# The last map but one turned by VectorE and a DMA round trip, and the last operations of GpSimd and VectorE in another order

**Profiler page.** How to read it: one execution, slowest core, us unless ns; L and a number is a source line. 1 busy time by engine, 2 the same in 40 slices (tenths; PEclk the granted TensorE clock), 3 DMA queues, 4 the chain that set the end, 5 groups by cost and what they waited for, 6 DMA issues and landing times.

```text
span 371.6 us, 8369 instructions; the slowest of 8 cores (367.4 to 371.8 us)
## 1 busy us (share of the span) xinstructions
PE 355.5 (96%) x2753; PEld 338.5 (91%) x2753; DVE 284.0 (76%) x567; ACT 240.3 (65%) x378; POOL 158.3 (43%) x141
## 2 busy tenths in 40 slices
PE   7799999997999999999999999999999999999991
PEld 6689898997999999999999999999999999999991
DVE  3776874695788788788877878788878878898755
ACT  5597866754857666675858566685766667475511
POOL 1335514545533445555343455543334555331442
PEclk9899999999999999999999999999999999999997
DMA  6300016146182645538184443718354562713112
GB/s 173 122 4 0 2 59 145 26 144 141 71 240 90 193 109 180 143 123 218 59 228 113 162 125 135 205 59 244 96 186 117 170 155 113 171 75 97 59 57 114
DMA packets 28555, 45.75 MB, mean 123 GB/s; under 512 B 3424, under 2 KB 20704, under 8 KB 28512
## 3 DMA queue, kind: packets, MB, share of 16 engines
q1 hardware_dynamic: 28368, 44.96, 41.6%
q10 hardware_dynamic: 144, 0.26, 0.2%
HBM read 26.07 MB, written 19.14 MB: 122 GB/s over the span
## 4 chain that ended last, share of the span: by engine, by line
PE 86%; DVE 4%; issue 4%; DMA 2%; ACT 2%; POOL 0%; POOLq 0%; DVEq 0%; SPq 0%; ACTq 0%
PE att_ps L893 55%; PE score_ps L851 15%; PE turn_ps L882 4%; PE turn_ps L884 4%; PE turn_ps L883 4%; DMA x_sb<-x 2%; DVE neg_max L602 1%; PE score_ps L836 1%; ACT probs L476 1%; PE turn_ps L866 1%; PE turn_ps L867 1%; PE turn_ps L868 1%; DVE y_sb L687 0%; DVE last_stats L702 0%; DVE queries L581 0%
## 5 line engine op out<-in xcount | busy, mean ns | idle before, releaser
L893 PEld LDWEIGHTS att_ps<-values,probs 128*128 128x128 f32 x2048 | 247.9, 191 | 10.9 <-issue 0.6
L893 PE MATMUL att_ps<-values,probs 128*128 128x129 f32 x2048 | 249.7, 274 | 0.2 <-POOL values L358 0.2
L476 ACT ACTIVATE probs<-score_ps,neg_max 128x1024 f32<-128x1024 f32 x128 | 142.6, 1114 | 94.7 <-DVE neg_max L602 94.3
L602 DVE TENSOR_REDUCE neg_max<-score_ps 128x1 f32<-128x1024 f32 x128 | 155.8, 1217 | 30.1 <-PE score_ps L851 28.6
L851 PE MATMUL score_ps<-queries 96*128 96x512 f32 x256 | 86.5, 420 | 4.1 <-ACT probs L476 2.3
L365 POOL TENSOR_TENSOR y_sb<-y_sb,x_sb 128x1024 f32<-128x1024 f32 x15 | 35.4, 2363 | 80.5 <-ACT y_sb L486 79.6
L335 POOL TENSOR_TENSOR x_lo<-x_sb,x_hi 128x1024 fp32r<-128x1024 f32 x15 | 35.4, 2360 | 68.9 <-ACT x_hi L433 63.1
L342 POOL TENSOR_TENSOR vt<-vt,value_bias 128x512 f32<-128x512 f32 x32 | 40.9, 1278 | 21.4 <-ACT vt L445 21.4
L851 PEld LDWEIGHTS score_ps<-queries 96*128 96x128 f32 x256 | 40.0, 191 | 5.7 <-issue 5.3
L655 DVE SCALAR_TENSOR_TENSOR pre<-att_ps,col_inv,vt 128x128 f32<-128x128 f32 x128 | 37.7, 345 | 6.4 <-DVE col_inv L646 2.9
L358 POOL TENSOR_TENSOR values<-vt,values 128x256 f32<-128x256 f32 (+1 forms) x45 | 33.6, 760 | 8.6 <-DVE values L636 8.6
(11 more groups left out here) (82 smaller groups left out, 209.6 us busy)
## 6 DMA issues: line engine op xcount, KB each, us to landing
x_sb<-x SPq DMA_DIRECT2D x15, 512.0 KB, 5.3
out<-y_sb SPq DMA_DIRECT2D x15, 512.0 KB, 2.6
shuffle<-squares SPq DMA_DIRECT2D x14, 512.0 KB, 3.4
shuffled<-shuffle SPq DMA_DIRECT2D x56, 128.0 KB, 3.6
q_stage<-q_shuffle SPq DMA_DIRECT2D x39, 128.0 KB, 3.6
queries<-q_shuffle SPq DMA_DIRECT2D x39, 128.0 KB, 3.8
q_shuffle<-q_parts SPq DMA_DIRECT2D x13, 256.0 KB, 3.2
x_sb<-x SPq DMA_DIRECT2D x2, 256.0 KB, 2.9
```

What stands on the lines that cost most here:

```text
L476: act.activation(to, score, ACT.Exp, bias=neg_max[:, p, k:k + 1], accum_out=row_sum[:, p, k:k + 1]).then_inc(exp_done, 1)
L602: dve.tensor_reduce(neg_max[:, b % 2, k:k + 1], score_ps[:, k % 2, :], AX.X, ALU.max, negate=True).then_inc(max_done, 1)
L893: done = pe.matmul(att_ps[:, (b * NO + g) % 2, at:at + VW], probs[:, b % 2, i, j * P:(j + 1) * P], values[:, b % 2, i, :], start=(i == 0 a ...
```

**Starting point.**

- time, median of 3 runs: 375.44 us (373.03 to 375.72)
- profiled execution: time, span of its slowest core: 373.53 us, 371.8 us
- spans of the 8 cores: 367.4 to 371.8 us
- granted TensorE clock of the cores: 0.988 to 0.997 of full speed
- busy: TensorE, VectorE, ScalarE, GpSimd: 96%, 76%, 65%, 43%
- ReLU from `shuffled` (L486), one: 1.14 us
- of map 14: aggregate, epsilon (L675, L677), starts: 357.77, 358.08 us
- first statistics of the last map (L702): 0.56 us
- last normalisation (L687), start: 367.77 us
- DMA of 512 KB, issue to landing: store, `shuffle` write: 2.6, 3.4 us

**Reference program.**

```python
x_q = jnp.einsum('dc,bcn->bnd', wq, x)          # 32 query channels, keys from the same weights
energy = jnp.einsum('bnd,bdm->bnm', x_q, x_k)   # 1024 x 1024 for each map
attn = softmax(energy, axis=-1)
attn = attn / (1e-9 + attn.sum(axis=1, keepdims=True))
x_v = einsum('dc,bcn->bdn', adj, x) + bv
x_r = einsum('bdn,bnm->bdm', x_v, attn)
t = einsum('dc,bcn->bdn', adj, x - x_r) + bt
t = (t - bn_mean) * rsqrt(bn_var + 1e-5) * gamma + beta
x1 = x + relu(t)
out = layernorm(x + x1)                          # over the 1024 points
```

**Change tried.** Map 14 takes the same way as maps 0 to 13. TensorE's `turn` and its semaphore are gone; the ReLU of map 14 reads `shuffled`. GpSimd's power for map 14 comes after the first two residual adds of the last map. On VectorE the second and third group of the last map come ahead of the statistics of map 14, and the normalisation of map 14 comes after the variance of the last map.

```diff
@@ sync
             for b in range(LAST):
-                if b < SHUFFLED:
-                    save_squares(b)
+                save_squares(b)
...
-                if b < SHUFFLED:
-                    load_shuffled(b)
+                load_shuffled(b)
@@ gpsimd
             root(LAST - 2)
             add_residual(LAST - 1)
-            root(LAST - 1)
             add_last_residual(0)
             add_last_residual(1)
+            root(LAST - 1)
             root(LAST)
@@ scalar, relu(b)
-                if b < SHUFFLED:
-
-                    act.wait_ge(shuffle_loaded[p], 16 * QUADS * (b // 2 + 1))
-                    act.activation(y_sb[:, p, :].rearrange("p (k q a) -> p q k a", k=NB, q=QUADS),
-                                   shuffled[:, p, :, :, :], ACT.Relu, bias=bn_shift[:, 0:1]).then_inc(relu_done, 1)
-                else:
-                    act.wait_ge(turned, 1)
-                    act.activation(y_sb[:, p, :], turn_ps[:, :], ACT.Relu,
-                                   bias=bn_shift[:, 0:1]).then_inc(relu_done, 1)
+                act.wait_ge(shuffle_loaded[p], 16 * QUADS * (b // 2 + 1))
+                act.activation(y_sb[:, p, :].rearrange("p (k q a) -> p q k a", k=NB, q=QUADS),
+                               shuffled[:, p, :, :, :], ACT.Relu, bias=bn_shift[:, 0:1]).then_inc(relu_done, 1)
@@ vector
             combine(LAST - 1, 2)
+            turn_squares(LAST - 1)
             statistics(LAST - 2)
             aggregate(LAST - 2)
             normalise(LAST - 2, slice(0, N), norm_done)
             combine(LAST, 0)
+            combine(LAST, 1)
+            combine(LAST, 2)
             statistics(LAST - 1)
             aggregate(LAST - 1)
-            combine(LAST, 1)
-            combine(LAST, 2)
-            normalise(LAST - 1, slice(0, N), norm_done)
             last_statistics(0)
             combine(LAST, 3)
             last_statistics(1)
...
             last_statistics(3)
             dve.wait_ge(last_stats_done, NL)
             variance(LAST, last_stats[:, :, :])
+            normalise(LAST - 1, slice(0, N), norm_done)
             for cols in HALVES:
                 normalise(LAST, cols, last_norm)
@@ tensor
             for k in range(NB):
                 attend(LAST, k)
-                if k == 1:
-                    turn(LAST - 1)
```

More of the change, by code:

```diff
@@ L61, in attention_kernel @@
     RUN = N // QUADS
-    SHUFFLED = LAST - 1
     PROJECTED = 3
@@ L174, in attention_kernel @@
         shuffle_loaded = [sem(f"shuffle_loaded{i}") for i in range(2)]
-        turned = sem("turned")
         relu_done = sem("relu_done")
@@ L648, in combine @@
                 if g == 0 and b >= 1:
[L650 to L653, removed]
+                    dve.wait_ge(squares_done, b)
                 for j in range(lo, hi):
@@ L935, in attend @@
                     attend_block(b, i, c)
[L937 to L943, removed]
             def turn_last(g):
```

**Effect.** The kernel now needs 0.87% more time.

The changed kernel took 378.42 us (median of 8 runs), the kernel before 375.36 us (8 runs). The ratio is 1.0087, with a 95% interval of 1.0060 to 1.0114: slower by 3.3 us, between 2.3 and 4.3. The profiled execution took 378.45 us; its slowest core, core 2, has a span of 376.9 us.

What follows compares the result with a forecast made beforehand. The prediction saw the end of the run as a race between TensorE's last-map sums and map 14's remaining work; 3.3 us of late last block plus about 1 us of store, given as 4.2, made 379.6 us, range 376.3 to 382.3.

Steps and rivals of the forecast that it cites:

- What is removed: On TensorE's queue: eight transposes go, about 0.9 us, a gain expected to be lost in waiting.
- The round trip: Map 14's way through memory: 7.5 us to the end of the last read's issue, then 3.1 us until it lands.
- The hold of the last block: On in-order VectorE: map 14's late statistics, aggregate and epsilon come first, so the last map's last block starts 3.3 us later.
- GpSimd's power hides the moved normalisation.: Near the end: map 14's normalisation on VectorE runs beside GpSimd's power and so adds no time.
- The store beside the last two: At the end: map 14's 512 KB store leaves just before the last two halves and shares their transfer, about 1 us.
- The way to the other side: If the trip took 7 us and not 10.5, nothing would wait and the time would be 375.4 us; no separate chance given.

**Why the prediction was right in its direction and a quarter too high.**

**Main cause.** The last work of map 14, the last map but one, now lies in the chain that ends the run. Through the round trip to memory and back the residual add of map 14 is done 13.1 us after its `pre` (the combined result before it is turned) is whole, and not 5.7. VectorE waits 1.8 to 2.3 us for it and then does map 14's statistics, ahead of the last block of the last map, and from there it shows no wait above 0.11 us until the last variance. The last epsilon ends 2.4 us later. Then map 14's normalisation and 512 KB store, put behind that variance, cost 1.1 to 1.2 us more. Together the stretch from `pre` to the end grew from 20.95 to 24.53 us, and the time by 3.3 us (ratio 1.0087, 1.0060 to 1.0114).

**How much is the trip and how much the order** has no single answer, for the two hang together. With the new order of GpSimd and VectorE alone, and TensorE still turning the map, the stretch grew by 2.4 us (ratio 1.0061, 1.0015 to 1.0106). With the round trip alone, in the old order, it grew by 8.0 us (ratio 1.0261, 1.0187 to 1.0334). With both it grew by 3.6. The order moves the same work into the last chain by hand, and so loses about two thirds of the 3.6 us even when the data are on time; beside it the round trip costs only 1.2 us more. With the old order the round trip stopped VectorE and TensorE for 7 us.

**Step by step.**

- *What is removed.* The prediction took 0.9 us off TensorE's queue and said it would be lost in waiting. TensorE was done with the sums 12.18 us after `pre` instead of 13.05, 0.87 less, and then stood 3.9 to 4.4 us for VectorE. Right.
- *The round trip.* It was priced from the map before: 7.5 us from the start of the square transpose to the end of the issue of the last read. In the trace of the changed kernel it was 5.97 us on core 2 (353.00 to 358.97), since the reads were issued 2.84 us after the write and not 4.36. Why that write landed sooner was not tried. Part of the 1.5 us came back in small waits between the steps that the prediction left out, as 0.17 us ahead of the square transpose. The residual add was expected 14.1 us after `pre` and was done after 13.1. The mechanism was right and this term 1 us too large.
- *The hold of the last block.* The prediction had VectorE take statistics, aggregate, epsilon and first statistics ahead of the last block and start that 3.3 us late. The trace shows this order and 2.3 us; the missing 1 us is that of the trip.
- *"GpSimd's power hides the moved normalisation."* This step failed. The power is GpSimd's one-column operation that makes the scale of the last map from its epsilon, and map 14's normalisation was expected to run beside it at no cost. It ran beside it, and the power became longer: 1.03 us instead of 0.55, and the last map's normalisation started 1.28 us after epsilon instead of 0.80. With TensorE turning the map, the new order, and the normalisation of map 14 put behind that of the last map, the two were 0.55 and 0.80 again. The term was 0 and measured 0.48 us.
- *The store beside the last two.* Estimated at 1 us, measured 0.6 to 0.7: without that store the stretch behind the last normalisation was 2.65 us, with it 3.35; in the kernel before it was 2.78. The sharing was right and the term somewhat too large.
- *The sum.* The prediction's terms, 3.3 and about 1, add up to 4.3, and it gave 4.2; 3.3 was measured. The larger chance had been given to slower by over 1%; the measured 0.87% lies just within 1%, with an interval that reaches over it, and the 1 us of the trip is the main difference. That the rest came out near is in part luck: the 0.48 us of the power, put at nothing, and the 0.3 to 0.4 us by which the store was put too high nearly cancel.
- *The way to the other side.* The prediction held that with data early enough nothing would wait and the time would be 375.4 us. This step failed too. The run with the new order alone shows otherwise: the data came 7.4 us earlier, nothing waited, and it was still 2.4 us slower, because three operations of 1.9 us stand where a normalisation of 0.8 stood, and normalisation and store of map 14 still come last. That the order has a price of its own was missed.

**A rival ruled out.** The last block's way through VectorE, TensorE and ScalarE, begun late, is not what sets the end. With the last block combined first it started 0.87 us earlier than in the kernel before, and the stretch from `pre` to the end was still 2.8 us longer than there. It was 0.8 us shorter than with the change as it stands, which is about the 0.9 us of the last block's work that had moved out of VectorE's full queue.

**What to carry to other kernels.**

In the middle of this pipeline the longer way didn't hold VectorE up (in the kernel before it stood 0.7 us for residual adds in the whole run, all of it at map 14, which doesn't take that way); at the end of the run the same way is paid, because the consumer's queue then holds the last result too. Before moving an operation to another place in an in-order queue, price the move with its data on time as well as late: here the new place cost 2.4 us without any wait, and it was still the better order once the data were late. Read the price of a transfer chain on two maps rather than one: in the kernel before, on core 4, the write took 4.25 us to land in the map that the prediction read, 2.87 us one map earlier, and 2.72 in the changed kernel on core 2.

**What the runs showed of the hardware.**

- VectorE's `tensor_scalar` over 1024 float32 columns holds up GpSimd's power over one column: the power took 1.03 us beside it and 0.55 alone, on all 8 cores, in the changed kernel and in that with the new order alone; moved apart, it took 0.55 again. The `tensor_scalar` kept its 0.81 us. The Trainium skill, page "SBUF — State Buffer", section "Who interferes with whom", says that the two engines share a pair of ports, which one instruction holds as a whole, and that `tensor_scalar` can be such an instruction. The traces agree in that the power was held and ended only behind the normalisation: 0.41 us behind it with the new order alone (372.47 and 372.88), 0.04 us in the changed kernel (372.50 and 372.54), where its record starts 0.18 us ahead. That it is longer by 0.48 us in both is not explained.
- With the round trip in the old order TensorE stood about 7 us without a matmul and went on at a granted clock of 0.50 (core 4), and 16 records took 3.65 us instead of 1.95. In the changed kernel it stood 3.9 to 4.4 us. On six of the eight cores the one transpose that followed ran at 0.50 and took 0.45 us instead of 0.30, and the last epsilon came 0.14 us later after the start of the last block than on the other two, where the granted clock was still 1.00.
- In the kernels with the round trip VectorE stands 0.3 to 0.5 us near the very end for nothing that the profile shows: 0.33 us before the normalisation of map 14, 0.48 before the last epsilon with the old order, 0.48 before the last map's normalisation with that of map 14 last. In each case that is 0.37 us more than at the same place without the round trip. In the changed kernel it costs nothing: the last map's normalisation starts 1.28 us after epsilon with the new order alone too. The cause was not tried and stays open.
